# Graph layer and LSTM on one core: row scales of the supports moved to ScalarE, supports placed anew around the ranks

**Profiler page.** How to read it: one execution, slowest core, us unless ns; L and a number is a source line. 1 busy time by engine, 2 the same in 40 slices (tenths; PEclk the granted TensorE clock), 3 DMA queues, 4 the chain that set the end, 5 groups by cost and what they waited for, 6 DMA issues and landing times.

```text
span 1900.2 us, 34371 instructions
## 1 busy us (share of the span) xinstructions
PE 1457.2 (77%) x8625; PEld 1166.5 (61%) x8625; DVE 1327.8 (70%) x4146; ACT 536.7 (28%) x1839; POOL 1285.5 (68%) x1317
## 2 busy tenths in 40 slices
PE   5378735665666665898888888989899888899992
PEld 3235523443434332487777777777777777899991
DVE  8689838777777773577777777777777644566665
ACT  1111100000000000043333343333333336666661
POOL 0427977787777775777777777777777730277773
PEclk9687868777677775599999999999999989999996
DMA  8101133333333363344444444444444573333334
GB/s 205 27 31 33 17 113 80 74 71 71 72 75 75 70 74 72 105 137 141 145 138 136 137 136 136 142 143 137 136 138 138 127 110 120 111 113 117 110 109 136
DMA packets 77431, 202.27 MB, mean 106 GB/s; under 512 B 28529, under 2 KB 30790, under 8 KB 76392
## 3 DMA queue, kind: packets, MB, share of 16 engines
q0 software_dynamic: 53808, 116.85, 26.1%
q1 hardware_dynamic: 23584, 84.98, 13.7%
HBM read 160.49 MB, written 41.10 MB: 106 GB/s over the span
## 4 chain that ended last, share of the span: by engine, by line
POOL 37%; PE 22%; issue 17%; DVE 12%; DMA 7%; ACT 3%; DVEq 1%; SPq 0%; POOLq 0%; ACTq 0%
POOL big_a L520 19%; POOL big_a L490 11%; PE bank L1555 10%; PE bank L1529 7%; DMA record_scratch<-stg_r,stg_i 5%; POOL record_scratch L462 4%; PE bank L1548 3%; POOL pr L468 2%; POOL pr L470 1%; ACT big_c L660 1%; DVE big_c L1154 1%; DVE big_c L1159 1%; ACT bank L653 1%; DVE listed L904 1%; DMA record_scratch<-stg_r,where_b 1%
## 5 line engine op out<-in xcount | busy, mean ns | idle before, releaser
L520 POOL DMA_INDIRECT big_a<-support_scratch,stg_g x636 | 608.2, 956 | 206.8 <-issue 191.9
L1529 PE MATMUL bank<-big_a,big_c 128*125 128x256 f32 x1272 | 416.3, 418 | 88.3 <-issue 55.3
L1034 DVE TENSOR_TENSOR big_b<-big_b,bank 125x256 f32 x881 | 367.6, 417 | 157.5 <-PE bank L1529 84.0
L1555 PE MATMUL bank<-big_c 128*128 128x125 f32 x3648 | 456.7, 277 | 26.9 <-DVE big_c L1159 23.8
L1555 PEld LDWEIGHTS bank<-big_c 128*128 128x128 f32 x3648 | 446.0, 192 | 48.5 <-issue 36.1
L1028 DVE TENSOR_SCALAR big_c<-consts_sb,listed 128x125 f32<-128x125 f32 x881 | 314.9, 358 | 73.2 <-PE bank L1529 64.7
L1504 PE MATMUL bank<-big_a,big_c 128*125 128x256 f32 x490 | 198.0, 524 | 171.6 <-issue 99.0
L490 POOL DMA_INDIRECT big_a<-support_scratch,stg_g x245 | 262.7, 1072 | 81.7 <-issue 66.4
L1529 PEld LDWEIGHTS bank<-big_a,big_c 128*125 128x125 f32 x1272 | 201.7, 197 | 179.9 <-DVE big_c L1028 93.2
L1504 PEld LDWEIGHTS bank<-big_a,big_c 128*125 128x125 f32 x490 | 102.1, 245 | 249.7 <-issue 160.8
L1548 PEld LDWEIGHTS bank<-xt,w_ih 128*128 128x128 f32 x1600 | 214.6, 196 | 12.1 <-ACT xt L576 0.9
(11 more groups left out here) (223 smaller groups left out, 1706.0 us busy)
## 6 DMA issues: line engine op xcount, KB each, us to landing
pr<-gate_input_scratch SPq DMA_DIRECT2D x64, 508.0 KB, 3.4
gate_input_scratch<-pr SPq DMA_DIRECT2D x50, 508.0 KB
big_a<-support_scratch,stg_g POOLq DMA_INDIRECT x881, 2.8
out<-big_a SPq DMA_DIRECT2D x5, 1120.0 KB
support_scratch<-pr SPq DMA_DIRECT2D x12, 448.0 KB
big_b<-in_x SPq DMA_DIRECT2D x2, 1904.0 KB
big_b<-in_x SPq DMA_DIRECT2D x1, 1792.0 KB
w_ih<-in_w_ih SPq DMA_DIRECT2D x1, 1024.0 KB
```

What stands on the lines that cost most here:

```text
L520: pool.indirect_dma_start(out=ring[:, s, :], out_offset=None, in_=sup_d, in_offset=bass.IndirectOffsetOnAxis(ap=stg_g[:, q, n:n + 1], axis ...
L1034: V.tensor_tensor(at, at, bank[4 + s % PSR][0:SEGS, 0:D], ALU.add).then_inc(added, 1)
L1529: mm(bank[4 + s % PSR][0:SEGS, 0:D], oneh[:, s % HOTS, 0:SEGS], ring[:, s, :], start=True, stop=True).then_inc(prod, 1)
L1555: return mm(bank[b + x][:, c * SEGS:(c + 1) * SEGS], w_hh[:, k, g:g + P], h_s[:, q, k, :], start=False, stop=True, skip_group_check=True)
```

**Timings so far.**

| what | value |
|---|---|
| time, median of 3 runs | 1907.85 us |
| the profiled execution's own time | 1901.99 us |
| its span in the profile | 1900.2 us |
| TensorE busy, mean granted clock | 1457.2 us (77%), 0.874 |
| VectorE busy | 1327.8 us (70%) |
| ScalarE busy | 536.7 us (28%) |
| GpSimd busy | 1285.5 us (68%) |
| first gather (L490) starts | 271.11 us |

**Reference program.**

```python
def _L0_gnn_ref(input, edge_index, edge_attr, W_weight, W_bias):
    support = jnp.einsum('ni,oi->no', input, W_weight) + W_bias       # 6250 x 256
    row, col = (edge_index[0], edge_index[1])                         # 100000 edges
    messages = support[col] * edge_attr[:, None]
    return jax.ops.segment_sum(messages, row, num_segments=N_NODES)
...
x = x + _L0_gnn_ref(_layernorm(x, axis=-1), edge_index, edge_weight, W_weight, W_bias)
x = x + _L0_ffn_ref(_layernorm(x, axis=-1)[None], ...)[0]             # LSTM and sums along the rows
```

**Modification.** For supports from the ninth on, ScalarE's copy out of PSUM also multiplies by the row scale, and GpSimd only adds the bias; the first eight are finished as before. The placement changes from 12 before the ranks, 10 among them, 10 behind them, 1 beside each permutation and 8 after the last, to 8, 10, 8, 2 beside each, and 4 after the last.

```diff
-FORE, RANKING, MID, BESIDE = 12, 10, 10, 1
+FORE, RANKING, MID, BESIDE = 8, 10, 8, 2
+UNSCALED = 2 * STORED
...
             def finish_support(t):
                 pool.wait_ge(raw_r, t + 1)
-                G.tensor_scalar(raw(t), raw(t), rstd[0:SEGS, t:t + 1], None, ALU.mult).then_inc(times_r, 1)
-                pool.wait_ge(times_r, t + 1)
+                if t < UNSCALED:
+                    G.tensor_scalar(raw(t), raw(t), rstd[0:SEGS, t:t + 1], None, ALU.mult).then_inc(times_r, 1)
+                    pool.wait_ge(times_r, t + 1)
                 G.tensor_tensor(raw(t), raw(t), b_gnn[0:SEGS, :], ALU.add).then_inc(pr_r, 1)
...
-                nc.scalar.copy(raw(t), bank[6 + t % 2][0:SEGS, 0:D]).then_inc(raw_r, 1)
+                if t < UNSCALED:
+                    nc.scalar.copy(raw(t), bank[6 + t % 2][0:SEGS, 0:D]).then_inc(raw_r, 1)
+                else:
+                    nc.scalar.activation(raw(t), bank[6 + t % 2][0:SEGS, 0:D], ACT.Copy, scale=rstd[0:SEGS, t:t + 1]
+                                         ).then_inc(raw_r, 1)
...
             for t in range(NB):
+                if t == UNSCALED:
+                    act.wait_ge(scaled, 1)
                 copy_support(t)
```

**After the run.** The edit saved 1.2% of the run time.

The changed kernel takes 1884.55 us, the median of 4 runs (1882.44 to 1886.94), against 1907.92 us for 4 runs of the kernel before (1904.38 to 1909.75): 23.4 us less, a ratio of 0.988 (95% interval 0.9861 to 0.9899). On another chip it took 1885.20 us against 1908.88 us, a ratio of 0.9876 (0.9855 to 0.9898).

The account below looks back on a forecast made before the run. The path was taken to run through the ranks (TensorE and VectorE), then GpSimd's supports between scatters, until the gathers. Savings of 6.5 + 6.1 + 11.4 = 24 us gave 1884 us, range 1876 to 1895.

Parts of the forecast that it names:

- GpSimd's last support starts everything behind it: Record loads are sent only after the last support, so GpSimd's last bias add, ending at 263.77 us, starts the rest.
- The tail behind the tenth scatter: After the tenth scatter start, 18.9 us would become 7.5: some 3 us of issuing and six adds; 11.4 us saved.
- The late first scatter: GpSimd, still finishing supports, issues the first scatter 6.1 us late; with fewer, cheaper supports it should wait instead, saving 6.1 us.
- The rounds: Ten scatter rounds, 6.37 us apart, would stay at 6.4 us: two adds replace a scale and an add; VectorE fills them.
- The earlier ranks: With eight supports ahead, TensorE's wait for a buffer goes; ranks start about 85 us, 6.5 us earlier, VectorE's work following.
- The way to end slower: TensorE stays at its low rate: two supports make 9.4 us a round, ten lose 30 us, about 1914 us; slower 0.04.

**Why the prediction was right, and where its sum was not.**

The main cause of the gain is that GpSimd lost the multiplication by the row scale. That made GpSimd ready before the first records, and it made room for a second support beside each scatter, so that the work behind the last scatter, for which the loads of the records wait, shrank from 18.9 to 7.6 us. Neither half does it by itself: with the scale moved and the supports left where they were, the kernel took 1899.05 us, 10.9 us less than before; with the supports moved and GpSimd still scaling, it took 1919.12 us, 9.2 us more; together they save 23.4 us.

Point by point:

- **That GpSimd's last support starts everything behind it** held: 17.7 us at the last add became 17.3 us at the first gather.
- **The tail behind the tenth scatter**, forecast to shrink by 11.4 us, shrank by 11.3. With one support beside each permutation in place of two, and all else as changed, the tail was 20.5 us and the time 1900.98 us: the order of the supports is what the freed GpSimd time buys.
- **The late first scatter**, forecast as 6.1 us to win, gave 5.2: issuing after the copied records still takes 0.94 us. GpSimd had been late because it was still finishing supports, as forecast, and also because these operations stretched while VectorE built one-hot matrices (an add of 0.72 us took 5.04); in the changed kernel GpSimd is through with them at 161.2 us, before VectorE begins these products at 165.8 us.
- **The rounds**, forecast to stay at 6.4 us, grew to 6.6 (179.31 to 238.52 us, by nine), which cost 1.9 us. VectorE is busy in these rounds almost without a pause, as the forecast had it, but over five of them it copied records every 6.72 us, against 6.41 us before and 6.43 us with the whole change but one support beside each permutation: the second support costs 0.3 us in each of these rounds. All nine took 58.6 us with one, 57.3 before and 59.2 with two, so it is not the whole 1.9 us; the rest was not told apart.
- **The earlier ranks** are the step that was mis-sized: "6.5 us earlier; VectorE's work behind them moves along". The start did come 7.1 us earlier, but the ranks' end only 2.4 us, because more of the ten supports among the ranks ran at TensorE's lower rate: eight instead of five, whose products take 1.9 instead of 1.03 us. Over eight traces the rank stage grew from 61.8 us with five such supports to 68.5 us with ten, 1.3 us each. Behind the ranks VectorE's stretch to the first records became another 0.7 us shorter. With twelve supports ahead again, and eight behind cut to four, the kernel took 1889.43 us beside 1885.20 us on one chip, and 0.9915 against 0.988 of the kernel before where each was measured beside it, so having four supports behind the ranks instead of ahead of them is worth some 4 to 7 us (on the one chip the intervals of the two ratios, 0.9855 to 0.9898 and 0.9878 to 0.9914, overlap).
- **The way to end slower**, TensorE too slow for two supports a round, did not come: a permutation with two supports took 5.3 us at the higher rate, with TensorE waiting for VectorE. From 185 to 212 us the granted clock was 1.00 instead of 0.82. More work did not keep the clock up everywhere, though: among the ranks it fell, as the point above shows.

The forecast of 1884 us thus met 1884.55 us partly by luck. Its sum of 24 us was 17.7 in the trace: 2.4 + 0.7 + 5.2 - 1.9 + 11.3. Of what lies between 17.7 and 23.4 us, 2 us stand behind the last add in this pair of traces (a span 19.7 us shorter), and the stages there vary: from the first gather to the next load of records it was 451.1 to 455.4 us, and from there to the end 1174.4 to 1180.9 us, over eight traces in which that code is the same. The rest is that the profiled execution of the kernel before was a quick one, 5.9 us under its median, the changed one 2.1 us under its own. That execution had only five supports at the lower rate; three later traces of kernels that also have twelve ahead of the ranks had five, six and seven, so a usual execution of the kernel before may have had longer ranks than the traced one. That could close the gap, but it is argued, not shown.

**What to carry to other kernels.**

When a helper engine interleaves its own stream with a chain that has its own latency, count what is left behind the last link: moving half of the helper's work to an engine with slack paid only 10.9 us until the freed time was filled with work that stood behind the chain. Test the two halves of such a change apart; here one alone lost 9.2 us. And when a stage starts earlier, look at the clock at which it then runs before counting the whole shift.

**What the runs showed of the hardware.**

TensorE's granted clock changed inside a stage whose instructions repeat, in step with its rounds of four ranks and one support. In the changed kernel it was 1.00 from 91 to 104.5 us, and TensorE had no gap above 0.56 us in that time. Then, up to 147 us, it was 0.50 (the level of 1.2 GHz) over each support and 0.99 to 1.00 (2.4 GHz) over most of the ranks that follow, a mean of 0.74 in each stretch of 7 us. The rounds with the lower level lie elsewhere in each trace (five to ten of ten supports), also in two traces of the same kernel. No run here shows what sets it.

GpSimd's issue of a scatter ends a fixed time behind the one-hot product that VectorE is running when the issue begins, as in these rows of the changed kernel:

```profile
192.26 1.48 DVE L964 TENSOR_TENSOR big_a<-big_c,slot_iota 125x2560 bf16<-125x2560 bf16 x1
192.87 2.29 POOL L463 DMA_INDIRECT record_scratch<-stg_r,where_b  x1 [0.89 <-DMA record_scratch<-stg_r,where_b]
```

The issue ends at 195.16 us, 1.42 us behind the end of the product (193.74). With the placement alone, the issue of 3.33 us at 230.69 ends 1.48 us behind the product that was running (125 x 3840, to 232.54). In the traces of five kernels (before, changed, scale alone, placement alone, one support beside) the issues that begin during such a product end 1.41 to 1.48 us behind it, but for the first of the stage in four of them (1.77 to 1.78 us); with VectorE idle an issue takes 1.54 to 1.61 us.

GpSimd's adds stretch too, as in the kernel before:

```profile
167.29 5.04 POOL L470 TENSOR_TENSOR pr<-pr,b_gnn 125x256 f32<-125x256 f32 x1
...
169.61 2.14 DVE L963 TENSOR_TENSOR big_a<-big_a,big_c 125x3840 bf16<-125x3840 bf16 x1
```

The Trainium skill, "SBUF — State Buffer", section "Who interferes with whom", says that a VectorE instruction with two SBUF inputs contends with a GpSimd instruction that reads SBUF; this add agrees with it (5.04 us beside such products, 0.72 us alone), but no run here separates it from other causes.
